# One input queue, weight scales read twice from PSUM, and sums of squares put on diagonals by products in column groups

**Profiler page.** One profiled execution on the slowest core, in us unless ns is written; L12 is line 12 of the kernel. 1 busy time (PEld: TensorE's weight loads), 2 busy tenths in 40 slices (PEclk: granted clock), 3 DMA queues, 4 the chain that ended last, 5 costly groups with the idle time before them and its releaser, 6 DMA issues.

```text
span 74.5 us, 1300 instructions; the slowest of 8 cores (72.3 to 74.5 us)
## 1 busy us (share of the span) xinstructions
PE 64.6 (87%) x469; PEld 50.2 (67%) x469; DVE 48.8 (65%) x124; ACT 46.2 (62%) x95; POOL 19.3 (26%) x27
## 2 busy tenths in 40 slices
PE   2920899999999999986999999999999999999720
PEld 0300365997859993965979959779566899978610
DVE  4911999999999977289399734927013306998240
ACT  3302999999999402478989865866822449890400
POOL 5900045555547631304349200000000000000120
PEclk9999559999999999999999999999999999999995
DMA  0799899100000000000000000000000000000004
GB/s 0 197 184 283 266 294 343 62 0 0 4 9 0 0 0 0 0 0 4 0 0 0 9 0 0 0 0 0 0 0 9 0 0 0 0 0 9 0 0 141
DMA packets 2022, 3.38 MB, mean 45 GB/s; under 512 B 352, under 2 KB 608, under 8 KB 2016
## 3 DMA queue, kind: packets, MB, share of 16 engines
q1 hardware_dynamic: 1872, 3.03, 14.8%
q10 hardware_dynamic: 144, 0.26, 1.2%
HBM read 3.03 MB, written 0.26 MB: 44 GB/s over the span
## 4 chain that ended last, share of the span: by engine, by line
issue 48%; DVE 26%; DMA 9%; POOL 6%; ACT 5%; POOLq 1%; PE 1%; DVEq 1%
DMA x<-hidden 9%; DVE prob L742 7%; DVE w_signed L750 4%; DVE ul L769 3%; POOL xn L980 2%; DVE prob L749 2%; DVE bn L708 2%; DVE x L800 2%; POOL q_parts L977 2%; ACT q_st L640 2%; ACT q_parts L627 2%; ACT k_st L634 1%; POOLq L75 1%; DVE xl L757 1%; POOL gain L942 1%
## 5 line engine op out<-in xcount | busy, mean ns | idle before, releaser
L937 POOL TENSOR_TENSOR w<-prob,w_signed 128x512 fp32r<-128x512 bf16 x8 | 9.9, 1239 | 12.8 <-DVE w_signed L750 12.8
L880 DVE TENSOR_REDUCE nmax<-ps 128x2 fp32r<-128x512 f32 x16 | 10.1, 683 | 2.4 <-PE ps L419 2.4
L645 ACT ACTIVATE prob<-ps 128x512 f32<-128x512 f32 x16 | 9.0, 596 | 2.9 <-PE ps L443 2.9
L942 POOL TENSOR_TENSOR gain<-ms,neg_half 128x2 f32<-128x2 f32 x2 | 1.4, 716 | 30.3 <-DVE ms L784 29.1
L277 PE MATMUL ps<-w,uh 128*128 128x256 f32 x32 | 8.7, 306 | 0.0
L224 PE MATMUL ps<-filler 128*128 128x512 bf16 x17 | 6.6, 514 | 1.4 <-DVE filler L803 1.4
L277 PE MATMUL ps<-w,ul 128*128 128x256 f32 x32 | 7.8, 278 | 0.0
L265 PE MATMUL ps<-xh,w 128*128 128x256 f32 x32 | 7.7, 321 | 0.1
L769 DVE TENSOR_TENSOR ul<-u,uh 128x512 fp32r<-128x512 f32 x8 | 7.0, 886 | 0.4
L233 PE MATMUL ps<-prob,group_ones 128*128 128x512 bf16 x8 | 3.8, 473 | 3.5 <-ACT prob L569 3.5
L265 PE MATMUL ps<-xl,w 128*128 128x256 f32 x32 | 6.7, 286 | 0.0
(11 more groups left out here) (110 smaller groups left out, 135.2 us busy)
## 6 DMA issues: line engine op xcount, KB each, us to landing
wfc<-w_fc SPq DMA_DIRECT2D x4, 256.0 KB, 6.6
wproj<-w_proj SPq DMA_DIRECT2D x4, 256.0 KB, 9.2
wqkv<-w_qkv SPq DMA_DIRECT2D x1, 384.0 KB, 9.4
x<-hidden ACTq DMA_DIRECT2D x1, 256.0 KB, 6.4
wo<-w_o SPq DMA_DIRECT2D x1, 256.0 KB, 8.7
y<-x SPq DMA_DIRECT2D x2, 128.0 KB, 1.8
rope_sb<-rope SPq DMA_DIRECT2D x1, 16.0 KB, 8.8
```

The lines of the kernel that those rows point to most:

```text
L645: e.activation(prob[:, :, w, :], halves(ps[:, ST_BANK[w % NST], :]), ACT.Exp, scale=HD ** -0.5).then_inc(a["exp_done"], 1)
L880: e.tensor_reduce(nmax[:, hp, t, :], halves(ps[:, MAX_BANK[m % NMAX], :]), AX.X, ALU.max, negate=True).then_inc(a["max_done"], 1)
L937: e.tensor_tensor(chunk_out(c), halves(w_mark[:, c, :]), halves(w_signed[:, c, :]), ALU.mult).then_inc(tern_done, 1)
```

**Timings so far.**

- measured time: 76.27 us, median of 3 (75.81 to 76.59)
- the profiled execution: 76.37 us, span of its slowest core 74.5 us
- spans of the eight cores: 72.3 to 74.5 us
- busy over the span: PE 64.6 us, VectorE 48.8, ScalarE 46.2, GpSimd 19.3
- VectorE on chunk 2: scale from PSUM 0.61 us up to the compare, compare 0.43, signed scale 0.42
- last ScalarE square of block 1 ends: 22.7 us
- first update of the residual, block 1: starts at 28.36 us
- first project products of block 2: start at 64.60 us
- last GpSimd gain: 70.58 us, 0.72 us long
- granted TensorE clock in the page's slices: 0.9 or more throughout, but 0.5 in slices 5 and 6 (7.5 to 11.2 us)

**Computes.**

```python
x = hidden                                   # 8 x 256 x 256, one sequence a core
x = x + 0.5 * ffn(layernorm(x), W_fc, W_proj)
x = x + attention(layernorm(x), Wq, Wk, Wv, Wo)   # 16 heads of 16, 4 key heads, rotary on half
x = x + 0.5 * ffn(layernorm(x), W_fc, W_proj)

def ffn(x, W_fc, W_proj):                    # 256 -> 1024 -> 256
    w1 = ternary(W_fc); w2 = ternary(W_proj)
    h = square(relu(x @ w1.T))
    h = h * rsqrt(mean(square(h), -1) + eps)
    return h @ w2.T

def ternary(w):                              # groups of 64 weights
    scale = clip(mean(abs(w)), 1e-8)
    return clip(round(w / scale), -1, 1) * scale
```

**Change tried.** Five things change. The hidden states are loaded on the same queue as the weights, behind chunk 0, and VectorE works on chunk 0 before it takes the statistics of the hidden states. The factor 0.5/64 moves into the matrix of ones, so that the group sum in PSUM is the scale but for its lower bound; VectorE reads PSUM twice, for the scale and for the signed scale, and compares last. The first block's squares become 32 x 32 products of u in four column groups of TensorE, so that a token tile's sum stands on four diagonals side by side. The second block's squares stay, but the ones products put each 32 tokens in a column group of their own, and the diagonal is read as in the first block; the rows and their turn go. The centring of the attention weights is split in two, one half behind the last projection of block 1, and some filler products, statistics and residual products change places.

```diff
-                if c >= 2:
-                    e.wait_ge(scale_done, c - 1)
+                    e.wait_ge(signed_done, c - 1)
...
             def weight_scales(c):
                 e.wait_ge(sum_done, c + 1)
-                e.tensor_scalar(w_scale[:, c, :], ps[:, SUM_BANK[c % 2], :], 0.5 / WG, SCALE_MIN, ALU.mult,
+                e.tensor_scalar(w_scale[:, c, :], ps[:, SUM_BANK[c % 2], :], SCALE_MIN, None,
                                 ALU.max).then_inc(scale_done, 1)
-            def ternary_parts(c):
+                e.wait_ge(sign_done, c + 1)
+                e.scalar_tensor_tensor(w_signed[:, c, :], ps[:, SUM_BANK[c % 2], :], SCALE_MIN, w_sign[:, c, :],
+                                       ALU.max, ALU.mult).then_inc(signed_done, 1)
+            def weight_marks(c):
                 e.wait_ge(scale_done, c + 1)
-                e.wait_ge(sign_done, c + 1)
                 e.tensor_tensor(w_mark[:, c, :], w_abs2[:, c, :], w_scale[:, c, :], ALU.is_gt).then_inc(mark_done, 1)
-                e.tensor_tensor(w_signed[:, c, :], w_scale[:, c, :], w_sign[:, c, :],
-                                ALU.mult).then_inc(signed_done, 1)
...
 # VectorE's order
+            weight_scales(0)
+            weight_marks(0)
             e.wait_ge(x_in, 16)
             ...
             centre(0, [x[:, t, :] for t in range(NT)])
-            weight_scales(0)
-            ternary_parts(0)
             least_squares(0)
             weight_scales(1)
-            ternary_parts(1)
+            weight_marks(1)
             inputs_low(0)
-            for c in range(2, 6):
+            for c in range(2, 5):
                 weight_scales(c)
-                ternary_parts(c)
-            weight_scales(6)
-            hidden_low(0, 0)
-            ternary_parts(6)
-            hidden_low(0, 1)
-            weight_scales(7)
-            ternary_parts(7)
-            hidden_low(0, 2)
+                weight_marks(c)
+            for c in range(5, NCHUNK):
+                weight_scales(c)
+                hidden_low(0, c - 5)
+                weight_marks(c)
             hidden_low(0, 3)
...
 # first block's sums (sum_squares)
-                        part = u[:, pair, S * m + P * t:S * m + P * t + P]
-                        mm = e.matmul(ps[:, SSQ_BANK, P * t:P * t + P], part, part,
+                        for q in range(P // QUAD):
+                            c0 = S * m + P * t + QUAD * q
+                            tokens = u[:, pair, c0:c0 + QUAD]
+                            mm = e.matmul(ps[QUAD * q:QUAD * q + QUAD, SSQ_BANK[ph], QUAD * t:QUAD * t + QUAD],
+                                          tokens, tokens, ...
...
 # second block's sums (sum_rows)
-                        q = NT * m + t
-                        mm = e.matmul(ps[QUAD * q:QUAD * q + QUAD, ROWS_BANK, 0:P], ones[:],
-                                      sq[:, pair, S * m + P * t:S * m + P * t + P], ...
+                        for q in range(P // QUAD):
+                            c0 = S * m + P * t + QUAD * q
+                            mm = e.matmul(ps[QUAD * q:QUAD * q + QUAD, SSQ_BANK[1], QUAD * t:QUAD * t + QUAD],
+                                          ones[:], sq[:, pair, c0:c0 + QUAD], ...
...
 # TensorE's order, block 1
             group_sums(0)
-            keep_busy(3, H_BANK[3])
-            group_sums(1)
+            keep_busy(5, H_BANK[3])
             turn(0, TURN_BANK)
+            group_sums(1)
...
+            centre_weights(0)
             group_sums(7)
-            for k in range(KD):
-                centre_weights(k)
             project_pair(0, 0)
...
             project_pair(0, 3)
-            keep_busy(3, H_BANK[3])
+            centre_weights(1)
...
 # TensorE's order, block 2
             project_pair(1, 0)
             sum_rows(0)
             project_pair(1, 1)
             sum_rows(1)
-            project_pair(1, 2)
             sum_rows(2)
             sum_rows(3)
-            turn_rows()
+            project_pair(1, 2)
             project_pair(1, 3)
...
 # queues
-            e.dma_start(x[:], hidden).then_inc(x_in, 16)      # ScalarE
+                if c == 0:                                    # SyncE, behind chunk 0
+                    e.dma_start(x[:], hidden).then_inc(x_in, 16)
```

More of the change, by code:

```diff
@@ L63 @@
 SUM_BANK = (0, 1)
-TURN_BANK, H_BANK, Y_BANK, SSQ_BANK = (2, 3), (4, 5, 6, 7), (2, 4), 3
-ROWS_BANK = 0
-WC_BANK = (5, 6)
+TURN_BANK, H_BANK, Y_BANK, SSQ_BANK = (2, 3), (4, 5, 6, 7), (2, 4), (3, 0)
+WC_BANK = 5
 XT_BANK, KP_BANK, QP_BANK, RP_BANK = (0, 1), (2, 4), (6, 7), (5, 5)
@@ L87, in macaron_kernel @@
         ones = sb("ones", [P, QUAD])
-        pick = sb("pick", [P, NT])
-        ident_mean = sb("ident_mean", [P, P])
+        diag_mean = sb("diag_mean", [P, QUAD])
         neg_half = sb("neg_half", [P, NT])
@@ L122, in macaron_kernel @@
         sq = sb("sq", [P, NPAIR, 512])
-        row_sums = sb("row_sums", [P, P])
-        on_diag = sb("on_diag", [P, NT, P])
+        on_diag = sb("on_diag", [P, NT, QUAD])
         ms = sb("ms", [P, NT])
@@ L162, in macaron_kernel @@
         ln_sem = [{n: sem(f"n{i}_{n}") for n in LN_SEMS} for i in range(3)]
-        FFN_SEMS = ("xh_done xl_done h_done relu_done u_done uh_act uh_dve ul_done y_done ssq_done sq_dve sq_act rows_done "
-                    "rows_out rows_turned ms_done gain_done x_done").split()
+        FFN_SEMS = ("xh_done xl_done h_done relu_done u_done uh_act uh_dve ul_done y_done ssq_done sq_dve sq_act "
+                    "ms_done gain_done x_done").split()
         ffn_sem = [{n: sem(f"f{i}_{n}") for n in FFN_SEMS} for i in range(2)]
@@ L172, in macaron_kernel @@
         stored = sem("stored")
-        CONSTANTS = 3 + NT + NT * P // QUAD
+        DIAGONALS = 1 + P // QUAD
+        IDENTITIES = DIAGONALS + NT
         block = ctx.enter_context(nc.Block())
@@ L243, in turn, with centre_weights @@
                             mm.then_inc(ln_sem[n]["turned"], 1)
-            def centre_weights(k_out):
-                if k_out == 0:
+            def centre_weights(half):
+                if half == 0:
                     e.wait_ge(wqkv_in, 16)
                     e.wait_ge(centring_made, 2)
-                e.wait_ge(ffn_sem[0]["relu_done"], 2 + k_out)
-                for k in range(KD):
-                    mm = e.matmul(ps[:, WC_BANK[k_out], 0:WCOLS], centring[:, int(k != k_out), :], wqkv[:, k, :],
-                                  start=k == 0, stop=k == KD - 1)
+                    e.wait_ge(ffn_sem[0]["relu_done"], 2)
+                else:
+                    e.wait_ge(a["wc_done"], 1)
+                for k_out in range(KD):
+                    for k in range(KD):
+                        mm = e.matmul(ps[:, WC_BANK, RCOL * k_out:RCOL * k_out + RCOL], centring[:, int(k != k_out), :],
+                                      wqkv[:, k, RCOL * half:RCOL * half + RCOL], start=k_out == 0 and k == 0,
+                                      stop=k == KD - 1, skip_group_check=True)
                 mm.then_inc(a["wcp_done"], 1)
@@ L281, in project_pair, with sum_squares @@
                         mm.then_inc(s["y_done"], 1)
-            def sum_squares(pair):
-                s = ffn_sem[0]
+            def sum_squares(ph, pair):
+                s = ffn_sem[ph]
                 e.wait_ge(s["u_done"], pair + 1)
@@ L288, in sum_squares @@
                     for t in range(NT):
-                        part = u[:, pair, S * m + P * t:S * m + P * t + P]
-                        mm = e.matmul(ps[:, SSQ_BANK, P * t:P * t + P], part, part,
-                                      start=pair == 0 and m == 0 and t == 0,
-                                      stop=pair == NPAIR - 1 and m == 1, skip_group_check=True)
+                        for q in range(P // QUAD):
+                            c0 = S * m + P * t + QUAD * q
+                            tokens = u[:, pair, c0:c0 + QUAD]
+                            mm = e.matmul(ps[QUAD * q:QUAD * q + QUAD, SSQ_BANK[ph], QUAD * t:QUAD * t + QUAD],
+                                          tokens, tokens, start=pair == 0 and m == 0 and t == 0,
+                                          stop=pair == NPAIR - 1 and m == 1, skip_group_check=True)
                 if pair == NPAIR - 1:
@@ L303, in sum_rows @@
                 if pair == 0:
-                    e.wait_ge(dve_const, CONSTANTS)
+                    e.wait_ge(dve_const, IDENTITIES + 1)
                 for m in range(2):
                     for t in range(NT):
-                        q = NT * m + t
-                        mm = e.matmul(ps[QUAD * q:QUAD * q + QUAD, ROWS_BANK, 0:P], ones[:],
-                                      sq[:, pair, S * m + P * t:S * m + P * t + P], start=pair == 0,
-                                      stop=pair == NPAIR - 1, skip_group_check=True)
-                if pair == NPAIR - 1:
[L312 to L321, removed]
+                        for q in range(P // QUAD):
+                            c0 = S * m + P * t + QUAD * q
```

(63 more changed lines are left out.)

**Effect.** New time over old: 0.9736, so faster.

The changed kernel took 74.38 us, median of six runs, and the kernel before 76.33 us beside it. The ratio is 0.9736, with a 95% interval of 0.9698 to 0.9775: 1.95 us less, a little over twice what was forecast. The forecast named 75.4 us with a range of 73.8 to 77.1 us. One of the six executions, 79.26 us with four cores at a clock of 0.83 to 0.87, is left out of the ratio.

The account below looks back on a forecast made before the run. It took the VectorE-GpSimd exchange of weights, capped by ScalarE, to bound the kernel until about 28 us, and TensorE the end. 76.27 - 1.8 + 1.1 = 75.6 us, taken as 75.4 us for clock and queue; range 73.8 to 77.1 us.

Parts of the forecast that it names:

- the end of the kernel: From block 2's sums to the last update, TensorE working almost without a gap: 1.1 us lost.
- the start: The stretch until about 28 us, weights passing between VectorE and GpSimd: 1.8 us gained.
- The price of the small products: End, ones products: 32 a pair at 30 ns, 0.95 us a pair, 3.8 us for 1.35 us.
- The round trip of the sums: End: the round trip goes, saving 0.8 us with its products.
- the wait for the gain: End: the first update no longer waits for the gain, saving 0.5 us.
- The period of a chunk: Start, VectorE and GpSimd: 1.65 us for 1.92 us, seven chunks, worth 1.3 to 1.9 us, capped near 1.5 us.
- 1.5, 0.5 and 0.2 us: Start: ScalarE's cap on the chunk gain, the early first chunk, and the four smaller diagonal reductions.
- the moved half of the weight centring: Half of the centring, moved behind the projections, falls in TensorE's slack; no cost counted.
- the clock: Clock and queue could give a little more, so 75.4 us was taken for 75.6 us.
- the early first chunk: Start: on one queue chunk 0 lands earlier, its 1.7 us of VectorE work done before the hidden states: 0.5 us.
- The hidden states, which I feared late: Start: late hidden states leave VectorE idle; start gives only 0.8 us, with 40 ns products 77.9 us; slower by over 1%: 0.14.

**Why the prediction was wrong.**

The direction was right and the size was not: 0.9 us less was forecast, 1.95 us less was measured. **The main cause of the measured gain is the end of the kernel**, where a loss had been forecast. With the second block's sums alone put back as rows that are turned, and in their old place, the changed kernel took 75.68 us for 74.38, and from its first hidden pair to the last update 10.73 us for 9.39 on the mean of eight cores. All the rest of the change together left 0.4 us against the kernel before (ratio 0.9945). That the measured time lay within the range of 73.8 to 77.1 us is partly luck: the end came out 2.0 us better than forecast and the start some 0.95 us worse.

**The price of the small products was the step that failed.** I took 30 ns for each of the 32 products of 32 columns a pair, an estimate from 40 ns for one of 128 columns, as if most of it were a cost for each instruction. The changed kernel shows 0.38 us for 32 of them and 0.96 us for 96, that is 10 to 12 ns: a quarter of the columns took about a quarter of the time, and four times as many products cost what the old ones did. I had 3.8 us for the four pairs; they took 0.38 + 0.96 = 1.34 us.

The Trainium skill, TensorE: Matmul & The Clock Gate, section "Wait — 56ns, not 53.3ns?", states that start to start never drops below about 25 ns however few the columns. The rows here differ, 10 to 12 ns for products that go in turn to four column groups, and the measurement decides; between two products of the same group it is 40 to 48 ns.

The Trainium skill, TensorE: Matmul & The Clock Gate, section "Part 3: Packing small matmuls — row/col tiling", states that products with different tile positions run concurrently in the array; the trace agrees: one of these products stands in it for 0.20 us, and 96 take 0.96 us.

**The round trip of the sums was priced rightly, the wait for the gain was not.** Before, TensorE went from the last pair of sums at 68.55 us to the last projection at 70.03 us, and the update then waited for the gain. The 2.2 us of TensorE's time for sums and turn (0.35 + 0.36 + 1.48) became 1.34 us, the 0.8 us that I had counted for the round trip. Another 0.2 us came from TensorE going over from projections to sums twice and no longer three times. I had counted 0.5 us more because the update would no longer wait for the gain. It still does, 0.09 us behind the gain's end where it was 0.10 us, and 0.62 us behind the start of the last product it needs where it was 0.90 us; that brought 0.3 us. Together these are the 1.34 us of the last stretch. The rows of the kernel before, core 0, with the update at 71.40 us:

```profile
70.50 0.28 PE L277 MATMUL ps<-w,ul 128*128 128x256 f32 x1
...
70.58 0.72 POOL L942 TENSOR_TENSOR gain<-ms,neg_half 128x2 f32<-128x2 f32 x1 [29.12 <-DVE ms L784]
```

Read along the gain, which ends the wait in both kernels, the same 1.34 us are some 1.1 us for projection 2, which now stands behind the last sums and not ahead of them, and some 0.2 us for the shorter way from the sums to the update. The sums with the turn might have been put ahead of projection 2 as well. By the rows (1.01 us for projection 2, 0.43 us for the turn, 1.37 us from there to the update) I estimate some 0.5 us for the order alone; no run shows it.

What I left out is 0.43 us on the other side: an output projection of attention now stands ahead of the first hidden pair, which starts 2.66 us for 2.24 us behind its input. The residual products of the first token tile, which the kernel before did in a wait of TensorE at 57.07 us, now stand behind that input too, so the loss is not made up later. The end was forecast at 1.1 us lost and brought 0.9 us, a miss of 2.0 us.

**The period of a chunk was right and better than said.** VectorE's compare no longer waits for GpSimd: 1.53 us a chunk (12.43 to 13.96 us is the first, on the slowest core) for 1.92 us, where I had forecast 1.65 us. A chunk with a subtraction of the high part in between took 2.13 us at the full clock, for 2.53 us with PSUM read once, since the subtraction no longer waits for GpSimd either. With PSUM read once again the period was 1.92 us and the kernel took 77.13 us, 2.75 us more; on a core at the full clock in both the last update came 1.64 us later.

The Trainium skill, SBUF — State Buffer, section "Who interferes with whom", states that a VectorE instruction with two SBUF inputs contends with a GpSimd instruction that reads SBUF, and one with at most one SBUF input, outside certain modes, does not. The traces agree: 0.95 us beside GpSimd for the compare with two inputs in SBUF, 0.68 us for the product with one in PSUM, beside GpSimd or not.

**The start brought less than the 1.8 us forecast.** That figure was not the sum of its terms either: 1.5, 0.5 and 0.2 us make 2.2 us. The first update came 1.33 us earlier on the slowest cores (28.36 to 27.03 us) and 1.16 us on the mean, and 0.66 us of it was given back before the first maximum. I had put the moved half of the weight centring into slack. It has none: with the centring put back ahead of the projections the update came 0.96 us later, the stretch behind it was 0.66 us shorter, and the kernel took 74.41 us, the same within its scatter. Nor was the clock in my sum. Six of eight cores fell to half clock (1.2 GHz) for part of 8 to 16 us, and ScalarE then worked without a gap from 15.27 us on; with eight more filler products the clock stayed at 2.4 GHz and the kernel took 73.64 us.

**The queue and the order of VectorE go together.** I had counted 0.5 us for the early first chunk. The hidden states, which I feared late, were not: with one queue VectorE went on to them straight from chunk 0. The queue alone in the kernel before gave about 0.3 us (75.92 us), because the hidden states pushed the second chunk back; taken out of the changed kernel it cost 2.5 us (76.89 us), because four cores got the first chunk about 2 us late, and VectorE now wants that chunk first. Undone one at a time, the end, the queue and the second PSUM read cost 1.3, 2.5 and 2.75 us, 6.55 us together where the whole change brought 1.95 (and the 2.75 us has some 1.1 us in it that came with a lower clock on the slowest cores): these parts are not a sum, and without the one queue or the second PSUM read the new order is slower than the old one.

On the slowest cores the account closes: 1.33 us at the first update, 0.48 us lost behind it (8.76 us for 8.28 to the first maximum), 0.43 us lost ahead of the hidden pairs, 1.34 us at the end, together 1.76 us, and the span went from 74.5 to 72.8 us. Why the first chunk lands late on some cores and not on others with two queues is open, as is why two of the cores that stood idle as long kept the clock: on core 7 TensorE worked 0.04 us between 6 and 8 us, and its clock stayed at 1.00.

**What to carry to other kernels.**

Price many small products by the columns they stream, and look for a row of the same column groups, before adding a cost for each instruction; a reduction whose sums already stand where they are needed saves a chain of engines, and its price is read from that chain when an update waits for the last of them. Where a wait has two partners, compare its end with the ends of both: here the profile named TensorE, and the gain had ended 0.09 us before the update on every core. Where two engines take turns at a buffer, put the instructions that read PSUM beside the other engine and the one with two SBUF inputs behind it. Read the landing of the first transfer on every core and not on the slowest alone: an order that wants one transfer first is only as good as its latest landing.

**What the runs showed that I had not expected.**

- Thirty-two fp32 products of 32 columns with their weight loads took 0.38 us and ninety-six 0.96 us.
- With two queues ScalarE could start on the first 256 KB at 4.0 to 4.4 us on four cores and at 5.5 to 7.0 us on the other four, in the kernel before and in the changed one alike; with one queue at 3.2 to 4.3 us on all eight, in each of the runs that had it.
- Eight more products of no use took 0.7 us off the kernel, since TensorE kept 2.4 GHz.
- The same half clock can come later: with PSUM read once, two of eight cores had it from 28 to 30 us, and the stretch behind the first update took 1.6 us longer on them.
